# Five small moves in a fused attention and feed-forward block: a GpSimd wait, two reordered transfers, a later first score, an earlier cast, an uneven last piece

### Which function is being tuned?

```python
x = L0_attn_x                                  # (4, 256, 512) float32
xn = layernorm(x)
# attention: 32 heads of 16 for the queries, one shared head for keys and values, causal
q = (xn @ wq).reshape(B, T, 32, 16); k = xn @ wk; v = xn @ wv
p = softmax(where(causal, einsum('bqhd,bkd->bhqk', q, k) / 4, -inf))
s = einsum('bhqk,bkd->bqhd', p, v).reshape(B, T, 512) @ wo
# feed-forward, each of the three weights with a rank-16 update (scale 2)
lin = lambda x, w, a, b: x @ w.T + 2 * (x @ a.T) @ b.T
g = silu(lin(silu(lin(xn, w1, A1, B1)) * lin(xn, w3, A3, B3), w2, A2, B2))
out = x + s * g
```

### Which lines change?

- GpSimd waits, after the third `max` step of each unit, until DVE has split the unit's maxima (`m_ready`); and before the low half of the third `w13` tile until all eight tiles of tokens are normalized.
- In `spread_keys` the transfer of k's second half is issued behind u's second half, not ahead of its last two transfers.
- In the first slot the first scores are made after group 1 instead of group 0.
- The first `wq` tile's split stands ahead of the first two transposes of the tokens in the list, not behind the third and fourth tiles' normalization.
- The last output columns' two pieces are of 384 and 128 tokens instead of 256 and 256.

```diff
 def piece_cols(step):
     _, half, d, piece = step
-    n = HALF // pieces(half, d)
-    return slice(piece * n, (piece + 1) * n)
+    if pieces(half, d) == 1:
+        return slice(0, HALF)
+    return slice(HALF - P, HALF) if piece else slice(0, HALF - P)
...
-             ("xt", 0), ("xt", 1), ("bridge",), ("stats", 1), ("ln", 1), ("xn", 2), ("xn", 3),
-             ("w", "wq", 0), ("w", "wq", 1), ("head", 0, 0), ("xlo", 0), ("xlo", 1),
+             ("w", "wq", 0), ("xt", 0), ("xt", 1), ("bridge",), ("stats", 1), ("ln", 1), ("xn", 2), ("xn", 3),
+             ("w", "wq", 1), ("head", 0, 0), ("xlo", 0), ("xlo", 1),
...
-                steps += [("max", a, n) for n in range(3) if MAX_AT[n] == k]
+                steps += [("max", a, n) for n in range(3) if MAX_AT[n] + (s == 0 and n == 0) == k]
...
             def spread_keys(half):
                 cols = slice(half * HALF, (half + 1) * HALF)
+                def move_keys():
+                    sp.wait_ge(k_ready, half + 1)
+                    sp.dma_start(kst[UPPER:UPPER + EXP_ROWS, cols].bitcast(F32),
+                                 kst[0:EXP_ROWS, cols].bitcast(F32)).then_inc(k_moved[half], 16)
                 sp.wait_ge(u_hi, half + 1)
                 for blk, part in ((0, 0), (1, 0), (2, 1)):
                     if part == 1:
-                        sp.wait_ge(k_ready, half + 1)
-                        sp.dma_start(kst[UPPER:UPPER + EXP_ROWS, cols].bitcast(F32),
-                                     kst[0:EXP_ROWS, cols].bitcast(F32)).then_inc(k_moved[half], 16)
+                        if half == 0:
+                            move_keys()
                         sp.wait_ge(u_lo, half + 1)
...
+                if half == 1:
+                    move_keys()
...
                     if step[1] == "wkv":
                         pool.wait_ge(xn_ready, 2)
+                    if step == ("w", "w13", 2):
+                        pool.wait_ge(xn_ready, 8)
...
+                elif kind == "max":
+                    _, u, k = step
+                    if k == 2:
+                        pool.wait_ge(m_ready, u + 1)
```

### Where does the old version spend its time?

How to read it: one execution, slowest core, us unless ns; L and a number is a source line. 1 busy time by engine, 2 the same in 40 slices (tenths; PEclk the granted TensorE clock), 3 DMA queues, 4 the chain that set the end, 5 groups by cost and what they waited for, 6 DMA issues and landing times.

```text
span 315.4 us, 6969 instructions
## 1 busy us (share of the span) xinstructions
PE 307.6 (98%) x2583; PEld 242.6 (77%) x2583; DVE 214.3 (68%) x766; ACT 124.7 (40%) x203; POOL 134.7 (43%) x132
## 2 busy tenths in 40 slices
PE   8999899999999999999999999999899999999996
PEld 4877688979777786878788688878678768687885
DVE  7995857745696968387796828798685673462544
ACT  3555434225325351624415162636526265642000
POOL 2633751406124182565214134648687212794000
PEclk9999999999999999999999999999999999999999
DMA  7958292202610622093072107313622000220122
GB/s 254 359 188 129 62 182 78 68 0 57 112 37 23 120 54 67 15 185 109 2 118 53 36 3 120 94 59 78 129 70 67 4 4 0 69 66 2 67 102 101
DMA packets 15561, 26.33 MB, mean 83 GB/s; under 512 B 2292, under 2 KB 3412, under 8 KB 15528
## 3 DMA queue, kind: packets, MB, share of 16 engines
q1 hardware_dynamic: 15528, 25.89, 33.9%
HBM read 16.63 MB, written 2.10 MB: 59 GB/s over the span
## 4 chain that ended last, share of the span: by engine, by line
PE 91%; DVE 4%; DMA 2%; SPq 1%; issue 1%; ACT 1%; DVEq 0%
PE bank L713 37%; PE bank L822 19%; PE bank_pair L790 5%; PE bank_pair L601 4%; PE bank_pair L602 4%; PE bank_pair L603 4%; PE bank_pair L777 3%; PE bank_pair L741 2%; PE bank_pair L774 2%; PE bank_pair L794 2%; PE bank_pair L748 2%; PE bank L722 2%; PE bank_pair L634 1%; DMA ust<-g 1%; SPq L520 1%
## 5 line engine op out<-in xcount | busy, mean ns | idle before, releaser
L713 PE MATMUL bank<-xsplit,w 64*128 64x512 f32 x1056 | 139.2, 392 | 0.0
L713 PEld LDWEIGHTS bank<-xsplit,w 64*128 64x128 f32 x1056 | 103.1, 185 | 13.4 <-issue 1.1
L1122 DVE CUSTOM_DVE_ANT_0 bank_pair<-bank_pair,mask 128x256 f32<-128x256 f32 (+1 forms) x256 | 82.8, 391 | 28.9 <-PE bank_pair L741 27.6
L1257 POOL TENSOR_SCALAR_AFFINE_SELECT p<-p 128x512 f32<-128x512 f32 (+1 forms) x48 | 37.9, 793 | 102.9 <-ACT p L966 102.7
L966 ACT ACTIVATE p<-bank_pair 128x1024 f32<-128x1024 f32 x48 | 48.3, 1025 | 58.7 <-PE bank_pair L774 57.4
L822 PE MATMUL bank<-w,xsplit 64*128 64x512 f32 x336 | 41.9, 390 | 0.3 <-PE bank L822 0.3
L1209 POOL TENSOR_TENSOR w<-raw,w 128x512 fp32r<-128x512 f32 x22 | 28.3, 1293 | 21.6 <-ACT w L876 21.3
L822 PEld LDWEIGHTS bank<-w,xsplit 64*128 64x128 f32 x336 | 32.2, 185 | 6.8 <-issue 1.5
L1122 DVE DVE_READ_ACCUMULATOR2_ANT rowmax<- 128x1 f32 x256 | 35.8, 140 | 0.0
L948 ACT ACTIVATE g<-bank 128x512 f32<-128x512 f32 x22 | 13.2, 598 | 49.8 <-PE bank L722 49.8
L1103 DVE SCALAR_TENSOR_TENSOR g<-g,bank 128x512 f32<-128x512 f32 x22 | 15.1, 685 | 15.2 <-ACT g L948 15.2
(11 more groups left out here) (122 smaller groups left out, 415.4 us busy)
## 6 DMA issues: line engine op xcount, KB each, us to landing
stack<-qsplit SPq DMA_DIRECT2D x48, 128.0 KB, 4.5
raw<-in_w13T SPq DMA_DIRECT2D x22, 256.0 KB, 4.7
raw<-in_w2T SPq DMA_DIRECT2D x11, 256.0 KB, 2.8
g<-in_x SPq DMA_DIRECT2D x8, 256.0 KB, 4.3
raw<-in_xT SPq DMA_DIRECT2D x8, 256.0 KB, 2.8
outT<-p SPq DMA_DIRECT2D x7, 256.0 KB, 2.0
raw<-in_wq SPq DMA_DIRECT2D x4, 256.0 KB, 4.6
stack<-mrow SPq DMA_DIRECT2D x64, 4.0 KB
```

The costliest lines, as they stand in the source:

```text
L713: mm = pe.matmul(bank[2 * half + w][:, :], w13[rows, t % 2, w, w_part, c * P:(c + 1) * P], x_parts(c, half)[m_part][rows], start=not strai ...
L1122: last = nc.vector.tensor_tensor_reduce(out=scores, in0=scores, in1=m, scale=1.0, scalar=-3.0e38, op0=ALU.add, op1=ALU.max, accum_out=out)
L1257: nc.gpsimd.affine_select(out=v, in_=v, compare_op=ALU.is_ge, fill=0.0, base=0, pattern=[[0, nh], [1, P]], channel_multiplier=-1).then_inc ...
```

### What were the times without the change?

| what | before |
|---|---|
| time, median of 3 runs (us) | 317.18 (316.54 to 317.37) |
| the profiled execution's own time (us) | 317.15 |
| its span (us) | 315.4 |
| TensorE matmuls busy (us, share) | 307.6 (98%) |
| DVE / ScalarE / GpSimd busy (us) | 214.3 / 124.7 / 134.7 |
| granted TensorE clock | 1.0 of full speed |
| `fin`'s multiplication of 512 tokens on DVE (us) | 0.69 |
| last TensorE matmul ends (us from the span's start) | 312.3 |

### Did it help?

The kernel needs nearly the same time, 0.48% less.

| what | before | after |
|---|---|---|
| time, median of 11 runs each (us) | 317.18 | 315.83 (314.84 to 316.61) |
| ratio, 95% interval | | 0.9952 (0.9932 to 0.9972) |
| span of the profiled execution (us) | 315.4 | 314.5 |
| its own time (us) | 317.15 | 316.19 |

A forecast was written before the change was run, and what follows sets the result against it. TensorE was taken to bound the kernel, busy 307.6 of 315.4 us. Gains of 0.8 to 1.4 us (transfers, scores) plus 0.8 us (merge), minus 0 to 0.1 us, made about 1.8 us: 315.4 us, between 314.7 and 316.5.

The forecast's parts named there:

- GpSimd's wait: At the row-maxima split: subtraction held back, DVE finishes about 1.4 us sooner, merge ends in time, TensorE's 0.8 us wait goes.
- the one on the transfers: At u's second half: u's last transfer issued 0.8 us earlier, so the matmul reading u starts 0.8 to 1.4 us sooner.
- The 3.23 us to landing: u's last transfer, issue to landing: may shrink too, as k's 100 KB no longer go ahead; no size given.
- The later scores: First scores: six more matmuls (0.7 us) ahead of q's wait end it; TensorE comes 0.5 us earlier to u's wait.
- The coupling of the two: Waits for q and u: the matmul reading u moves by 0.8 to 1.4 us, not by 0.5 plus 0.9.
- The tail: Last pieces: final two DVE operations shorten from 0.42 to 0.28 us, but the 384 piece ends 0.6 us later; 0 to 0.1 us lost.
- q's earlier cast: Early stretch that DVE bounds: removes 0.3 us there, gains nothing in time.
- The rival way to a slower kernel: GpSimd's sixteen waits delay low halves and masks; TensorE waits 0.2 us a unit, 3.2 us, giving 318.6 us; slower: 0.04.

### Why the prediction came near, and where it was wrong

The prediction was 315.4 us between 314.7 and 316.5, by a gain of about 1.8 us; measured are 315.83 us and 1.35 us less than before. The direction and the range held; two of the sum's terms and two smaller steps did not.

The main cause of the measured gain is GpSimd's wait. Before, DVE's second operation of the split of the row maxima took 1.21 us at 221.66 us beside a GpSimd subtraction. The merge behind it (DVE's addition of a rank-16 update into rows of `raw`) therefore came late, and TensorE, whose next matmul takes the PSUM pair that the merge reads, stood 0.8 us. With the wait the operation takes 0.17 us and TensorE's wait is absent; it is absent in all three profiled kernels that have GpSimd's wait, and in the five without it TensorE stood there 0.8 us four times and 0.4 us once. Alone this part made the kernel 0.27% faster, 316.37 against 317.07 us (interval of the ratio 0.9948 to 0.9998). This step of the prediction was right, mechanism and size: 0.8 us forecast and seen.

The step that failed is the one on the transfers: that u, issued 0.8 us earlier and with k's 100 KB out of its way, lets TensorE start 0.8 to 1.4 us sooner. With the order changed alone u landed at 39.48 us instead of 39.44, and with the later scores at 39.65 us; that pair of changes took 317.11 us, the time before being 317.07. One or two of u's 96 parts landed 1.1 to 2.2 us after the others, and shortly after an instruction fetch (a packet of 16 KB on another DMA queue) had ended. The 3.23 us to landing had been taken for a queue; the median of 2.0 us in the same view showed that one transfer was the exception. Added TensorE instructions moved all work so far that the fetch ended before u was issued. In that pair of kernels TensorE waited for u neither with k's copy ahead nor behind, and the new order did bring u 0.76 us earlier: the 0.8 us of the earlier issue was sound by itself, and what the prediction left out was the fetch that sets when u lands.

The later scores were to end q's wait. With the order changed alone q's wait was 1.0 and u's 0.5 us; the later scores removed the first and lengthened the second to 1.7 us. The coupling of the two was forecast, but not that all of it would be lost. In the changed kernel q's wait did not even end (0.7 us after 0.5): an issue of u's first half lay beside an earlier instruction fetch and took 1.41 us, and q's copies behind it left 1.08 us later.

The tail was forecast at 0 to 0.1 us lost, and lost 0.27 us. DVE's durations were right (0.55 and 0.29 us), but DVE was not what bounded the end. The twelve matmuls of 128 tokens started 0.107 us apart (310.26 to 311.44 us), hardly closer than those of 256 tokens before (0.12 us), so TensorE ended at 311.72 us, after DVE was free at 311.61 us.

q's earlier cast was forecast to change nothing, as DVE bounds that stretch. It cost 0.23 us: ScalarE's queue is in order, the weights landed late enough that its casts came at 7.30 and 7.92 us, and the 0.62 us cast stood ahead of the transposes' casts. ScalarE's square root for the layer norm, on which DVE waits, is behind them (9.39 us instead of 9.17 with the cast put back).

The rival way to a slower kernel, sixteen GpSimd waits delaying its low halves until TensorE stands, did not come: GpSimd's idle time before its weight subtractions rose from 21.6 to 39.8 us in the page, and TensorE waits for none of them. The other GpSimd wait, for the normalized tokens, had no term in the sum; it shortened a DVE stretch from 2.09 to 1.00 us that bounds nothing.

The forecast gain was thus 0.8 us of GpSimd's wait plus 1.0 us that the transfers did not reliably give, and that the total came so near is in part luck. In the changed kernel's profile 0.46 us did come at u's place, about what the two small losses took back. The new order is not needed for that: with GpSimd's wait alone and the old order the same stretch gained 0.52 us (10.91 us, against 11.43 before). The fetch near u was 0.93 to 0.98 us long in the three profiled kernels with GpSimd's wait and 1.40 to 1.69 us in the five without it, and it ended earlier in those three; no run shows why, so the cause of this part stays open. Changing the order alone gave 316.74 us (ratio 0.9983, 0.9968 to 0.9998), so a small gain by it, in executions other than the profiled one, is not ruled out. The measured parts, 0.70 us for GpSimd's wait and none for the order with the later scores, do not add up to the 1.35 us; with the cast and the pieces put back the kernel took 315.44 us, 1.63 us less than before. The intervals, some 0.5 to 0.8 us to either side, do not tell whether the parts help each other.

### What carries over to other kernels?

A tiny DVE operation that lasts seven times its usual duration in some of its units points at GpSimd beside it; delaying GpSimd behind it is free where its results have slack. When a transfer lands much later than the median of its kind, or its issue takes much longer, look for what else was moved at that moment, instruction fetches too, before reordering the queue. On an in-order engine a cast that is moved up to fill an idle gap fills it only if its data have landed; and a smaller last piece helps only down to the size at which matmuls still get shorter.

### What did the runs show of the hardware that was not expected?

- An instruction fetch of 16 KB near u lasted 0.93 to 1.69 us and came with one or two of 96 parts of another transfer landing 1.1 to 2.2 us late; without a fetch in the way the same transfers landed within 2.3 us.
- A fetch also held issues back: in the eight traces 36 issues of the sync engine took over 0.9 us (the others took 0.33 to 0.90 us), and every one of the 36 lay beside a packet of queue 8 and ended 0.30 to 0.42 us after it.
- Of DVE's two split operations, 0.17 us each in most units, both were held beside GpSimd, the one with a single operand in SBUF too: they ended 0.02 and 0.04 us after the subtractions there.
- 128 added TensorE instructions that only test a semaphore long set ran 0.107 us apart (127 of them from 1.5 to 15.1 us) and put the first transpose at 15.46 instead of 7.13 us.
- A matmul of 128 columns came 0.107 us after the one before, one of 256 columns 0.12 us.
